# Flamingo block with routed experts on one core: the rank matmul at the end of the pair step, placing in the next step

### Which function is being tuned?

```python
def attention(p, k_v):                       # p: layer-normed x, k_v: context
    kv = k_v @ W_k.T + b_k
    out = jnp.einsum('bij,bjd->bid', p, kv)
    sim = jnp.einsum('bid,bjd->bij', out, kv) * scale
    sim = (sim - mean(sim)) * rsqrt(var(sim) + 1e-6) * ln_gamma + ln_beta
    return softmax(sim)

def ffn(x):                                  # x: 2048 tokens, layer-normed
    scores = softmax(x @ gate_weight.T)      # 8 experts
    topk_w, topk_idx = top_k(scores, 2)
    topk_w = topk_w / (sum(topk_w) + 1e-20)
    cw = zeros((T, 8)).at[arange(T)[:, None], topk_idx].add(topk_w)
    g = silu(einsum('th,efh->tef', x, w_gate)) * einsum('th,efh->tef', x, w_up)
    y = einsum('te,teh->th', cw, einsum('tef,ehf->teh', g, w_down))
    return y + silu(x @ sw_gate.T) * (x @ sw_up.T) @ sw_down.T

x = x + tanh(g_xattn) * attention(layernorm(x), ctx)
x = x + tanh(g_ffn) * ffn(layernorm(x))
```

### What was edited?

TensorE issues the rank matmul of a pair after all thirds and the similarities of the step. VectorE takes the gate and hidden products of the second third ahead of `route_choose`, and does `route_place` in the next step, behind the norm of the attention (for the last such pair ahead of the last `route_choose`). ScalarE takes the exponentials of the similarities behind the split of the sixth eighth. GpSimd scatters both tiles behind the tokens' low halves.

```diff
@@ gpsimd, step(m)
                 if m:
                     third_low_half(m - 1, 2)
-                    scatter(m - 1, 0)
                 eighth_low_half(i)
                 root_x1(n)
                 eighth_low_half(i + 1)
+                tokens_low_half(n)
                 if m:
+                    scatter(m - 1, 0)
                     scatter(m - 1, 1)
-                tokens_low_half(n)
                 eighth_low_half(i + 2)
@@ scalar, step(m)
                 split_eighth(i + 4)
-                if n + 1 < NPAIR:
-                    exp_sims(n + 1)
                 third_high(m, 1)
                 exp_router(m)
                 third_tanh(m, 2)
                 split_eighth(i + 5)
+                if n + 1 < NPAIR:
+                    exp_sims(n + 1)
                 third_high(m, 2)
@@ vector, step(m)
                 attention_norm(n)
                 if m == 0:
                     shared_low(5)
+                else:
+                    route_place(m - 1)
                 if q < NPAIR:
                     attention_x_stats(q)
...
                 if m:
                     shared_out(m - 1, 1)
+                third_gate(m, 1)
                 if q < NPAIR:
                     attention_logits(q)
+                third_hidden(m, 1)
                 route_choose(m)
-                third_gate(m, 1)
                 if q < NPAIR:
                     attention_top(q)
-                third_hidden(m, 1)
-                route_place(m)
                 third_gate(m, 2)
                 third_hidden(m, 2)
                 half_low_half(m)
@@ tensor, step(m)
                 third_gate(m, 1)
                 third_up(m, 1)
-                router_ranks(m)
                 third_gate(m, 2)
                 third_up(m, 2)
                 if m + 3 < NPAIR:
                     sims(m + 3)
+                router_ranks(m)
```

### What does the profiler show before the change?

The page is one execution under the profiler, slowest core; times in us unless marked ns, Lnnn a source line. Parts: engine busy times, 40 slices in busy tenths (PEclk is TensorE's granted clock), DMA queues, the critical chain, the costliest instruction groups (busy, mean ns, idle before and its releaser), DMA issues.

```text
span 570.5 us, 11470 instructions
## 1 busy us (share of the span) xinstructions
PE 486.2 (85%) x3474; PEld 318.0 (56%) x3475; DVE 341.3 (60%) x778; ACT 201.4 (35%) x393; POOL 312.8 (55%) x360
## 2 busy tenths in 40 slices
PE   4979395978959596886788999999999999999990
PEld 2437264756636464655464666666666666666650
DVE  2787779597885969787744444445444544444440
ACT  2666454755654574665241111111111111111110
POOL 1034566592946658394723456565656565656561
PEclk9979699897979799898799999999999999999996
DMA  8993649877697867769482355544544454455443
GB/s 277 413 305 121 198 118 76 274 76 238 116 166 197 157 206 69 209 103 225 72 155 84 68 78 89 92 75 77 89 92 74 79 88 90 74 81 90 87 74 37
DMA packets 56891, 75.38 MB, mean 132 GB/s; under 512 B 28000, under 2 KB 28256, under 8 KB 56352
## 3 DMA queue, kind: packets, MB, share of 16 engines
q1 hardware_dynamic: 37728, 36.19, 23.6%
q0 software_dynamic: 9920, 21.01, 21.3%
q10 hardware_dynamic: 9216, 17.83, 17.6%
HBM read 47.31 MB, written 23.50 MB: 124 GB/s over the span
## 4 chain that ended last, share of the span: by engine, by line
DMA 45%; DVE 25%; issue 9%; ACT 8%; SPq 4%; PE 4%; POOL 3%; POOLq 1%; ACTq 0%; DVEq 0%
DMA out<-rows,add_rows 26%; DMA stage<-wsrc 10%; DMA meta<-meta_d 5%; DVE rows L1158 4%; SPq L356 2%; DVE x_term L905 2%; DVE act_h L840 2%; ACT stage L638 2%; DMA x_d<-wr 2%; DVE wr L926 2%; DMA out<-rows 1%; DVE stats_x L947 1%; SPq L357 1%; ACT wr L581 1%; PE d_ps L1284 1%
## 5 line engine op out<-in xcount | busy, mean ns | idle before, releaser
L415 POOL TENSOR_TENSOR wr<-stage,wr 128x544 f16<-128x544 f32 x56 | 72.9, 1306 | 67.2 <-ACT wr L641 67.0
L539 POOL DMA_INDIRECT out<-rows,add_rows x39 | 62.6, 1605 | 67.6 <-DVE rows L1158 57.6
L1372 PE MATMUL d_ps<-wr,stage 128*128 x351 | 82.1, 379 | 1.0 <-DVE stage L877 1.0
L1355 PE MATMUL u_ps<-wr,slots_t 128*128 x468 | 82.6, 313 | 0.0
L1355 PE MATMUL g_ps<-wr,slots_t 128*128 x468 | 76.2, 313 | 1.7 <-DVE act_h L871 0.9
L1158 DVE TENSOR_SCALAR rows<-d_ps,meta,ffn_gate 128x512 f32<-128x512 f32 x39 | 31.6, 810 | 61.9 <-DMA out<-rows,add_rows 56.7
L1355 PEld LDWEIGHTS g_ps<-wr,slots_t 128*128 128x128 f16 x468 | 45.5, 98 | 31.3 <-issue 3.4
L1242 PE MATMUL u_ps<-ring,ws 128*128 128x256 f16 x480 | 59.0, 280 | 0.9 <-DVE act_h L854 0.9
L503 POOL DMA_INDIRECT ring<-hid_d,gather_rows x41 | 41.2, 1004 | 33.7 <-POOL gather_rows L499 31.3
L877 DVE COPY stage<-sim_ps 128x768 f16<-128x768 f16 x39 | 21.7, 557 | 60.6 <-PE sim_ps L1363 60.6
L1284 PE MATMUL d_ps<-ws,hid_t 128*128 128x512 f16 x240 | 55.2, 379 | 2.8 <-POOL hid_t L427 2.7
(11 more groups left out here) (189 smaller groups left out, 811.9 us busy)
## 6 DMA issues: line engine op xcount, KB each, us to landing
stage<-wsrc ACTq DMA_DIRECT2D x64, 272.0 KB, 4.4
wr<-ssrc SPq DMA_DIRECT2D x4, 1088.0 KB, 14.3
wr<-xT SPq DMA_DIRECT2D x4, 1024.0 KB, 15.7
wr<-x SPq DMA_DIRECT2D x8, 512.0 KB, 6.8
x_d<-wr SPq DMA_DIRECT2D x16, 256.0 KB, 3.2
rows<-x_d SPq DMA_DIRECT2D x16, 256.0 KB, 4.3
out<-rows SPq DMA_DIRECT2D x16, 256.0 KB, 7.7
hid_d<-wr SPq DMA_DIRECT2D x9, 256.0 KB, 6.1
```

Of the source, the lines that this page charges most:

```text
L415: pool.tensor_tensor(w[:, 1, :], stage[:, i % STAGES, :], w[:, 0, :], ALU.subtract).then_inc(eighth_low, 1)
L539: pool.indirect_dma_start(out=out, out_offset=bass.IndirectOffsetOnAxis(add_rows[:, 1 - r:2 - r], 0), in_=rows[:, 1 - r, :], in_offset=Non ...
L1355: mm = pe.matmul(ps[:, 0:F], xs[:, a, c, :], w[:, b, at + c * F:at + (c + 1) * F], start=(c == 0 and i == 0), stop=(c == HC - 1 and i == 2))
L1372: mm = pe.matmul(d_ps[:, p, :], act_t[:, p, a, c, :], w[:, b, DOWN + c * H:DOWN + (c + 1) * H], start=(c == 0 and i == 0), stop=(c == FC - ...
```

### How long did it take before?

| | |
|---|---|
| time, median of 3 | 571.12 us |
| profiled execution, its own time | 572.24 us |
| its span | 570.5 us |
| TensorE busy (PE) | 486.2 us, 85% |
| VectorE busy (DVE) | 341.3 us, 60% |
| GpSimd busy (POOL) | 312.8 us, 55% |
| ScalarE busy (ACT) | 201.4 us, 35% |
| stretch 140 to 190 us (pair steps) | PE 43.59, DVE 38.22, ACT 30.27, POOL 33.34 us busy of 50; DMA share 0.79; granted clock 0.93 |

### What was predicted before the run?

The prediction took VectorE's nearly unbroken work, closed through ScalarE, to set the pair step, not TensorE: 571.1 us, less 14.0 of VectorE's waits, plus 3 for the last pair, gives 560 us, range 549 to 572.

### Did it help?

Slower: a run takes 4.3% more time than it did.

The changed kernel takes 597.88 us (median of 4 runs, 591.68 to 598.82) beside 572.11 us for the kernel before: a ratio of 1.0428 (which is not the quotient of the two medians), 95% interval 1.0347 to 1.0509. It is slower, where 560 us was forecast. Medians and ratios leave out a run that took over 1.5% more than the fastest of its kernel.

A forecast was written before the change was run, and what follows sets the result against it.

The forecast's parts named there:

- The sum, 571.1 - 14.0 + 3: Whole kernel: time before, less VectorE's wait for the router's exponentials, plus the last pair's later logits, giving 560 us.
- most of TensorE's wait would reappear elsewhere: Pair steps: TensorE's 39.7 us wait for the choice of experts should mostly return as later idle time.
- The gain of 14 us from VectorE's wait for the router's exponentials: Pair steps: with placing a step later, VectorE's seven waits, 14.0 us in all, leave the loop.
- the 2 us of the forecast: Pair step: the 2 us taken as saved, set against some 3 us more waiting for ScalarE if a load comes late.
- all VectorE work of the loop stays: Pair steps: VectorE's work is only put in another order, none of it removed.
- The 3 us for the last pair: Last pair's gather of ranks: a microsecond or three more, as its logits wait for the previous pair's placing.
- The forecast of the way it could end slower: Late load before the similarities' exponentials: VectorE and third high half wait 3 us more a step, near 578 us; slower 0.13.

### Why was the prediction wrong?

The changed kernel was forecast at 560 us, in a range of 549 to 572, and takes 597.88 us; that it could end slower had a chance of 0.13.

**The main cause.** The change put the four scatters of a pair, which write 8 bytes a row to a table in memory, into one block right behind the tokens' low halves, where the step's transposes and stores begin. Done alone on the kernel before, that edit makes it take 596.86 us, beside 575.73 us for the kernel before in the same set of runs, and VectorE then waits 36.0 us for a root that GpSimd takes behind the block; with the scatters moved late the changed kernel comes down to 576.9 us. In the changed kernel the block acts in two ways. The block holds GpSimd for 4.8 us ahead of a weight half, behind which ScalarE may issue its next load: with four products of the same length in the scatters' place and no scatters in the steps, a step took 30.8 us, with neither 27.1. And the transfers that run with and behind the scatters are slow: with the scatters in place a step took 36.7 us, and a transpose that took 3.4 us to land beside the products took 11.7. In the burst of the step the core moved 133 to 205 GB/s with the scatters in it and 273 to 369 without. Then the load that is waited for lands late, and the exponentials, the last high half and the next tanh stand behind it. That is 9.6 us a step, where taking the scatters out of the kernel before gave 2.4 (32.7 to 30.3 us). The difference, 7.2 us, less the 3.2 us that the new order is worth without scatters, is the 4.0 us by which a step grew; the last pair lost another 8.5 us.

**The step that failed.** The sum, 571.1 - 14.0 + 3, had the moved scatters as nothing: they appeared in no term, and no reason was given, although the diff moved them and the trace of the kernel before has each as an indirect transfer that holds GpSimd for about 1 us. The prediction looked for the limit of a step among the engines' busy time and waits and never asked what the moved transfers would meet. They turned out to cost the changed kernel 9.6 us a step.

**That most of TensorE's wait would reappear elsewhere: right for the changed kernel.** Its wait for the choice fell from 39.7 to 2.3 us, and 22.1, 21.2 and 10.9 us of waits for GpSimd, for VectorE's hidden products and for ranks came in their place. With the rank matmul alone put back, the wait was 60.3 us, a step took the same 36.7 us, and the kernel took 604.48 us, 7 more, which isn't clear of noise. But that is so while the scatters make the loads late; without them the wait may not be slack, as the next point says.

**The gain of 14 us from VectorE's wait for the router's exponentials: the wait went, the gain isn't shown.** With the scatters out of the steps in both kernels, the changed order takes 27.1 us a step and the order before 30.3: the whole order is worth 3.2 us a step, more than the 2 us of the forecast. No run shows that this comes from the exponentials; with it TensorE's granted clock rose from 0.90 to 1.00, which points at TensorE's wait as well. ScalarE's part of the change alone is worth nothing on the kernel before (573.95 beside 575.73 us).

**That all VectorE work of the loop stays: wrong, and by luck on the good side.** From pair 1 to pair 6 VectorE was busy for 130.35 us before and 113.22 after. Nearly all of this is one instruction of 128x2 elements, which took 3.56 us a step before and about 0.3 after; the profile before has it on the chain of work that ended last, with 2% of the span. These 3.3 us a step were not forecast, and the kernel became slower in spite of them.

**The 3 us for the last pair: too small.** The logits of the last pair wait for the placing of the pair before, and that now waits behind a low half that ScalarE's late split holds up: TensorE waits 10.9 us, where "a microsecond or three" was allowed. With that placing put back into its own step the kernel took 586.7 us, 11 less.

**The forecast of the way it could end slower: half right.** It said that a late load ahead of the exponentials would cost 3 us a step and give 578 us. The load is late (ScalarE waits up to 8.0 us for a load, 4.9 before), and VectorE waits 43.3 us for what stands behind. But it gave the load no cause, and so had no size for it. The cause isn't the load's size: with the loads cut to an eighth of their bytes they were still waited for up to 6.9 us, and the kernel took 590.88 us. Nor is it the order on ScalarE: with exponentials and high half put ahead of the split the kernel took 588.63 us, and the wait moved to the next tanh.

**What stays open** is how four transfers of 128 rows of 8 bytes slow others; no run here takes them apart further. Nor are the losses additive: moving the scatters late gave 21 us, the exponentials and the last high half put ahead of the split 9, and the last placing 11, but all three together took 601.92 us; there a load came to be issued right behind the scatters and was used 13.3 us later.

### What carries over to other kernels?

When a diff moves small transfers, ask first what they will run beside: price them by a stretch with them and one without (GB/s at the same DMA share), not by their bytes or their issue time. A wait that is taken off one engine is worth only what the loop allows; to see that worth, take the suspected other cost out of both kernels and compare the step, as was done here with the scatters (27.1 us a step in the changed order, 30.3 in the order before). And where table writes are needed only later, gather them there: the changed order with all scatters behind the steps, the last but one pair placed in its own step, and the first tanh and the last low half moved ahead of late splits, took 566.68 us, 0.9823 of the kernel before. With the scatters alone moved behind the steps it took 575.65 us, no gain over the kernel before, as the end of the pairs then took the time that the steps had saved.

### What did the runs show of the hardware?

Four indirect stores of 128 rows of 8 bytes slowed the other transfers of the core for some 10 us, while the DMA engines counted as busy: behind them the core moved 99 GB/s at a share of 0.98 in the changed kernel with scatters, split and last placing moved together (184 to 192 us), and beside them 133 to 205 GB/s at 0.96 to 1.21 in the changed kernel; the same stretch without scatters had 273 to 369 GB/s at 0.85 to 1.09. A transpose that landed after 4.4 us without scatters in the steps, and after 3.4 with GpSimd held by products instead, took 7.3 us in the kernel before, with two scatters just ahead of the transposes, and 11.7 with four among them. The scatters' own packets are hardly seen. The DMA view of the kernel after from 195 to 220 us (packets, MB, share of 16 engines; then the landing time of the second transpose), and the transpose from 167 to 192 us with the scatters taken out:

```profile
q0 software_dynamic: 128, 0.00, 0.6%
...
ring<-slots_t SPq DMA_TRANSPOSE x1, 11.7
```
```profile
ring<-slots_t SPq DMA_TRANSPOSE x1, 4.4
```

The Trainium skill, "DMA: Bandwidth & Descriptors", section Specifications, asks for at least 512 B in a transfer for the line rate, since below that the engine reads, modifies and writes. The slow transfers beside 8-byte writes are in keeping with that, but no run here shows that this mechanism is what slows the packets of other queues.

VectorE's busy time fell by 24 us with no work taken from it. A tensor_scalar of 128x2 elements took 3.56 us at 188.84 in the kernel before, and 0.30 us at 200.65 in the kernel after, while GpSimd issued scatters:

```profile
200.65 0.30 DVE L905 TENSOR_SCALAR x_term<-moments_x 128x2 f32<-128x2 f32 x1
```

In the kernel before, GpSimd ran four products without a pause from 187.82 to 192.36 us, and the VectorE instruction ended at 192.40; one step later they ended at 224.95 and 224.99. So here a short VectorE instruction beside GpSimd's products lasted until their run was over, twelve times as long as beside scatters.
